# A chunked delta rule on compact 32x32 tiles instead of 128x128 tiles

**Trace summary.** One profiled execution on the slowest core, in us unless ns is written; L12 is line 12 of the kernel. 1 busy time (PEld: TensorE's weight loads), 2 busy tenths in 40 slices (PEclk: granted clock), 3 DMA queues, 4 the chain that ended last, 5 costly groups with the idle time before them and its releaser, 6 DMA issues.

```text
span 946.5 us, 9896 instructions; the slowest of 8 cores (933.9 to 946.5 us)
## 1 busy us (share of the span) xinstructions
PE 826.9 (87%) x3779; PEld 442.8 (47%) x3779; DVE 457.6 (48%) x899; ACT 323.7 (34%) x488; POOL 96.6 (10%) x112
## 2 busy tenths in 40 slices
PE   5788888946999797998899978898999989789998
PEld 2477855422444333564344433475444445543443
DVE  1165522164786263663588354453343226944322
ACT  1353201300466312453346630443502235534121
POOL 0064600020100000100100000200100032100000
PEclk9777955776999898999999989999799987999999
DMA  7940000000000000000000000200000000000000
GB/s 179 267 138 2 1 1 1 0 0 1 0 1 1 1 0 1 1 1 1 0 1 1 1 1 0 90 1 1 1 0 1 0 1 1 1 1 1 0 1 11
DMA packets 10404, 16.79 MB, mean 18 GB/s; under 512 B 3890, under 2 KB 6964, under 8 KB 9844
## 3 DMA queue, kind: packets, MB, share of 16 engines
q1 hardware_dynamic: 10356, 16.16, 6.0%
HBM read 15.89 MB, written 0.26 MB: 17 GB/s over the span
## 4 chain that ended last, share of the span: by engine, by line
PE 63%; DVE 13%; issue 5%; ACT 4%; POOL 1%; POOLq 0%; ACTq 0%; DVEq 0%; PEldq 0%
PE banks L640 58%; DVE work L1588 5%; ACT work L2026 1%; ACT L2026 1%; PE banks L784 1%; POOL work L2401 1%; PE banks L675 1%; PE banks L744 1%; ACT sq L2026 1%; DVE hT L1466 1%; PE banks L790 0%; DVE delta L1918 0%; PE banks L660 0%; ACT km L2026 0%; POOLq L603 0%
## 5 line engine op out<-in xcount | busy, mean ns | idle before, releaser
L2026 ACT ACTIVATE work<-banks 128x512 f32<-128x512 f32 (+8 forms) x266 | 175.9, 679 | 281.0 <-PE banks L640 273.7
L640 PE MATMUL banks<-work,weights 128*128 128x512 f32 (+3 forms) x440 | 213.0, 612 | 7.3 <-DVE work L1798 2.3
L640 PE MATMUL banks<-delta 128*128 128x128 f32 (+7 forms) x700 | 120.7, 359 | 19.8 <-DVE delta L1918 5.9
L640 PEld LDWEIGHTS banks<-work,weights 128*128 128x128 f32 (+2 forms) x440 | 80.7, 193 | 105.6 <-issue 87.6
L1588 DVE TENSOR_REDUCE work<-banks 128x1 f32<-128x512 f32 (+3 forms) x192 | 113.3, 621 | 28.6 <-PE banks L640 27.4
L640 PEld LDWEIGHTS banks<-delta 128*128 128x128 f32 (+2 forms) x700 | 91.2, 223 | 48.3 <-issue 27.9
L640 PE MATMUL banks<-km,qs 128*128 128x512 f32 (+5 forms) x224 | 95.2, 451 | 7.9 <-DVE work L1588 2.7
L1856 DVE TENSOR_TENSOR work<-work,banks 128x512 f32<-128x512 f32 x64 | 44.0, 688 | 100.5 <-ACT work L2026 76.9
L640 PE MATMUL banks<-hT,weights 128*128 128x512 f32 x156 | 82.4, 638 | 2.0 <-ACT work L2026 1.2
L640 PE MATMUL banks<-qa,km 128*128 128x512 f32 (+5 forms) x256 | 72.0, 375 | 0.4
L640 PE MATMUL banks<-work 128*32 128x512 f32 (+8 forms) x778 | 66.9, 404 | 4.0 <-ACT work L2026 3.8
(11 more groups left out here) (259 smaller groups left out, 802.2 us busy)
## 6 DMA issues: line engine op xcount, KB each, us to landing
weights<-in_mo_gate SPq DMA_DIRECT2D x1, 2048.0 KB
weights<-in_mo_up SPq DMA_DIRECT2D x1, 2048.0 KB
weights<-in_mo_down SPq DMA_DIRECT2D x1, 2048.0 KB, 8.3
weights<-in_ff_w SPq DMA_DIRECT2D x1, 1024.0 KB
delta<-in_de_taps SPq DMA_DIRECT2D x1, 768.0 KB, 6.9
delta<-in_levels SPq DMA_DIRECT2D x1, 320.0 KB, 5.5
delta<-in_band_qk SPq DMA_DIRECT2D x1, 320.0 KB
delta<-in_band_kq SPq DMA_DIRECT2D x1, 320.0 KB
```

Of the source, the lines that this page charges most:

```text
L640: return pe.matmul(o, lhsT, rhs, start=start, stop=stop, skip_group_check=True)
L2026: return act.activation(o, i, fn, **k)
```

**Timings so far.**

| | before |
|---|---|
| median of 3 runs | 947.19 us (946.91 to 948.2) |
| span of the profiled execution, slowest core | 946.5 us |
| spans of the 8 cores | 933.9 to 946.5 us |
| busy PE / DVE / ACT / POOL | 826.9 / 457.6 / 323.7 / 96.6 us |
| chain that ended last, by engine | PE 63%, DVE 13%, issue 5%, ACT 4%, POOL 1% |
| granted TensorE clock 120 to 160 us | 0.50 to 0.56 |
| granted TensorE clock 60 to 80 us | 1.00 |

**Reference program.**

```python
q = silu(_causal_dwconv(x @ Wq, conv_q))        # k and v alike
beta = sigmoid(x @ Wb)
fs, fl = _fir(vh, fir_short), _fir(vh, fir_long)    # 3 and 31 taps
...
def _delta_rule_chunkwise(q, k, v, beta, chunk=32):
    q = _l2norm(q)
    k = _l2norm(k)
    v = v * beta[..., None]
    kb = k * beta[..., None]
    q, k, v, kb = map(rs, (q, k, v, kb))         # to chunks of 32 tokens
    tri = jnp.triu(jnp.ones((chunk, chunk), bool), 0)
    T = jnp.where(tri, 0.0, -(kb @ jnp.swapaxes(k, -1, -2)))
    for i in range(1, chunk):
        T = T.at[..., i, :].add(jnp.einsum('...j,...jl->...l', T[..., i, :], T))
    T = T + jnp.eye(chunk, dtype=T.dtype)
    u = T @ v
    w = T @ kb
    def step(S, xs):
        qi, ki, ui, wi = xs
        attn = jnp.where(fmask, 0.0, qi @ jnp.swapaxes(ki, -1, -2))
        u2 = ui - wi @ S
        oi = qi @ S + attn @ u2
        return (S + jnp.swapaxes(ki, -1, -2) @ u2, oi)
    S, o = jax.lax.scan(step, S0, (mv(q), mv(k), mv(u), mv(w)))
```

**Patch.**

- The convolution is now one matmul per projection; ScalarE multiplies by the last tap, and VectorE adds the other three with a scalar-tensor-tensor operation each. The joined weights and their 768 KB load are gone; the masks are 32 columns wide.
- Grams are 32x32 per head and chunk, in two orientations (128 matmuls), laid out compactly as 128x512 over all 64 pairs of head and chunk; the inverse is done in one pass of four doublings. The right operand of each product is spread into block-diagonal tiles, whose zeros GpSimd writes once at the start. The matmuls for all own scores (64) stand ahead of the doublings.
- The state is a compact 128x32, one head per 32 partitions, and every chunk's state is kept. `spread_w` and `spread_k` are block-diagonal weights. Outputs (124 matmuls) are taken behind the scan instead of in it.
- Of the 32 later FIR taps, 8 are issued ahead of and beside the levels, and the other 24 after the mask of the own scores.

```diff
@@ -196,7 +194,7 @@
...
-    a["de_taps"] = np.stack([n(s + "conv_" + c).T for c in "qkv"]).reshape(1, -1).repeat(P, 0)
+    a["de_taps"] = np.concatenate([n(s + "conv_" + c) for c in "qkv"], 1)
@@ -339,41 +338,37 @@
...
+        X = A.take(NT, DH, CHUNK)
...
+        spread_X = A.take(NT, DH, CHUNKS, CHUNK)
+        spread_Y = A.take(NT, CHUNKS, DH, CHUNK // 2)
...
+        spread_w = A.take(NC, DH, CHUNK)
+        spread_k = A.take(NC, DH, DK)
...
+        gram_joins = A.take(LEVELS, L)
...
@@ -519,7 +514,30 @@
...
+        def upper(ap, n):
+            s = 1 << n
+            return ap.rearrange("p a (b k) -> p a b k", k=2 * s)[:, :, :, 0:s]
+        def packed(ap, n):
+            return ap.rearrange("p (a b k) -> p a b k", a=NC, k=1 << n)
+        def rows_of(n):
+            return slice(32 * n, 32 * (n + 1))
+        blocks_X = spread_X.rearrange("p t h c k -> p (t h) c k")
+        tiles_X = X.rearrange("p t h k -> p (t h) k")
+        AHEAD, BESIDE = 4, 1
+        def join(engine, n):
+            return engine.tensor_tensor(gram_joins[:, n, :].rearrange("p (a k) -> p a k", k=CHUNK), gram_T.rearrange("p t h k -> p (t h) k"),
+                                        bc(joins[n], 1, NC), ALU.mult)
@@ -1250,12 +1268,9 @@
             def solve(kind):
...
                 for c in range(3):
...
+                    mm(banks[:, c, :], dw["de_w"][:, c * P:(c + 1) * P], h).then_inc(sig["conv_ready"], 1)
+                mm(banks[:, 3, :], dw["de_wb"], h).then_inc(sig["conv_ready"], 1)
                 fill(FILL_SOLVE[0])
...
                 for x in range(2):
@@ -1269,92 +1284,99 @@
                     for t in range(NT):
                         m = pe.transpose(s1[:, x, t * P:(t + 1) * P], rs_x[:, x * NT + t, :], ident[:, :])
...
+                pe.wait_ge(*due("beta_step", 1))
+                pe.wait_ge(*due("qk_done", 2))
+                def grams(held_in, left, right):
+                    for t in range(NT):
+                        for c in range(CHUNKS):
+                            for n in range(DH):
+                                r, tok = rows_of(n), slice(t * P + c * CHUNK, t * P + (c + 1) * CHUNK)
+                                m = mm(banks[rows_of(c), held_in[n], t * CHUNK:(t + 1) * CHUNK], left[r, tok], right[r, tok])
+                    m.then_inc(sig["gram_ready"], 1)
+                def own_scores():
+                    for c in range(NC):
+                        for n in range(DH):
+                            r, tok = rows_of(n), slice(c * CHUNK, (c + 1) * CHUNK)
+                            m = mm(banks[r, HEADS + n, tok], k_T[r, tok], q_T[r, tok])
+                    m.then_inc(sig["at_ready"], 1)
+                def turn_X():
+                    for t in range(NT):
+                        m = pe.transpose(banks[:, TURN, t * P:(t + 1) * P], X[:, t, :, :].rearrange("p h k -> p (h k)"), ident[:, :])
+                    m.then_inc(sig["xt_ready"], 1)
+                grams(range(HEADS, HEADS + DH), kb_T, k_T)
+                pe.wait_ge(*due("qk_done", 3))
+                grams(TURNED_GRAM, k_T, kb_T)
+                pe.wait_ge(*due("xa_ready", 1))
+                pe.wait_ge(*due("gram_done", 2))
+                turn_X()
                 pe.wait_ge(*due("qk_done", 4))
...
+                for src, bank in ((kb_T, STATE_TERM), (vb_T, UPDATE)):
                     for t in range(NT):
...
+                        m = pe.transpose(banks[:, bank, t * P:(t + 1) * P], src[:, t * P:(t + 1) * P], ident[:, :])
                     m.then_inc(sig["tok_ready"], 1)
...
+                own_scores()
+                for n in range(1, LEVELS + 1):
+                    half = CHUNK // 2
+                    pe.wait_ge(*due("xb_ready", 4 * n))
+                    pe.wait_ge(*due("joined", n))
+                    for t in range(NT):
+                        for x in range(DH):
+                            m = mm(banks[rows_of(x), PAIR, t * CHUNKS * half:(t + 1) * CHUNKS * half],
+                                   gram_joins[:, n - 1, (t * DH + x) * CHUNK:(t * DH + x + 1) * CHUNK],
+                                   upper(spread_X[:, t, x, :, :], n))
+                    m.then_inc(sig["y_ready"], 1)
+                    pe.wait_ge(*due("yb_ready", 4 * n))
+                    pe.wait_ge(*due("xt_done", n))
+                    if n == 1:
+                        pe.wait_ge(*due("tok_done", 2))
+                    for t in range(NT):
+                        for c in range(CHUNKS):
+                            m = mm(banks[rows_of(c), UPDATE, t * DH * half:(t + 1) * DH * half], XT[:, t, c, :],
+                                   spread_Y[:, t, c, :, :].rearrange("p h k -> p (h k)"))
+                    m.then_inc(sig["z_ready"], 1)
+                    if n < LEVELS:
+                        pe.wait_ge(*due("xa_ready", n + 1))
+                        turn_X()
+                pe.wait_ge(*due("xb_ready", 4 * (LEVELS + 1)))
+                for src, bank in ((kb_tok, PAIR), (vb_tok, UPDATE)):
+                    for t in range(NT):
+                        for x in range(DH):
+                            m = mm(banks[rows_of(x), bank, t * P:(t + 1) * P], src[:, t, rows_of(x)],
+                                   spread_X[:, t, x, :, :].rearrange("p c k -> p (c k)"))
+                    m.then_inc(sig["wu_ready"], 1)
+                pe.wait_ge(*due("kb_done", 4))
+                for c in range(NC):
+                    if c == 0:
+                        pe.wait_ge(*due("ub_ready", 1))
+                    else:
+                        if c == 1:
+                            pe.wait_ge(*due("wb_ready", 4))
+                        pe.wait_ge(*due("S_ready", c))
+                        at = (c % 2) * DK
+                        mm(banks[:, STATE_TERM, at:at + DK], spread_w[:, c, :, :].rearrange("p h k -> p (h k)"), states[:, c, :])\
+                            .then_inc(sig["ws_ready"], 1)
+                        pe.wait_ge(*due("u2_ready", c))
+                    if c < NC - 1:
+                        mm(banks[:, TURN, 0:DK], spread_k[:, c, :, :].rearrange("p h k -> p (h k)"), u2[:, c, :], start=(c == 0),
+                           stop=False).then_inc(sig["su_ready"], 1)
+                pe.wait_ge(*due("at_masked", 1))
+                for c in range(NC):
+                    tok = slice(c * CHUNK, (c + 1) * CHUNK)
+                    if c:
+                        for n in range(DH):
+                            r = rows_of(n)
+                            mm(banks[r, HEADS + n, tok], states[r, c, :], q_T[r, tok], start=False, stop=False)
+                    for n in range(DH):
+                        r = rows_of(n)
+                        m = mm(banks[r, HEADS + n, tok], u2[r, c, :], within[r, c, :], start=(c == 0), stop=(c == NC - 1))
@@ -1861,61 +1879,89 @@
...
             def solve(kind):
...
+                for c in range(3):
+                    dve.wait_ge(*due("acc_ready", c + 1))
+                    for back in range(1, CONV):
+                        if back > 1:
+                            dve.wait_ge(*due("conv_step", 3 * c + back - 1))
+                        tap = CONV * c + CONV - 1 - back
+                        dve.scalar_tensor_tensor(qkv_s[:, c, back:L], banks[:, c, 0:L - back], conv_w[:, tap:tap + 1],
+                                                 qkv_s[:, c, back:L], ALU.mult, ALU.add).then_inc(sig["conv_step"], 1)
+                dve.wait_ge(*due("beta_raw", 1))
                 dve.tensor_scalar(beta_t, beta_t, 0.5, 0.5, ALU.mult, ALU.add).then_inc(sig["beta_step"], 1)
...
                 dve.tensor_copy(rs_x.rearrange("p a (h n) -> p (a h) n", h=DH), bc(rs_y[:, :], 2, DK)).then_inc(sig["rsx_ready"], 1)
...
+                dve.wait_ge(*due("beta_step", 1))
                 dve.tensor_tensor(k_T, qkv_s[:, 1, :], s1[:, 1, :], ALU.mult).then_inc(sig["qk_done"], 1)
...
                 dve.wait_ge(*due("qk_done", 1))
                 dve.tensor_tensor(kb_T, k_T, beta_t, ALU.mult).then_inc(sig["qk_done"], 1)
...
+                dve.tensor_tensor(q_T, qkv_s[:, 0, :], s1[:, 0, :], ALU.mult).then_inc(sig["qk_done"], 1)
+                dve.wait_ge(*due("silu_ready", 3))
+                dve.tensor_tensor(vb_T, qkv_s[:, 2, :], beta_t, ALU.mult).then_inc(sig["qk_done"], 1)
+                gram = banks[:, HEADS:HEADS + DH, 0:P].rearrange("p h (t k) -> p t h k", t=NT)
+                everywhere = lambda ap: ap.unsqueeze(1).unsqueeze(1).broadcast_to([P, NT, DH, CHUNK])
+                dve.wait_ge(*due("gram_ready", 1))
+                dve.tensor_tensor(X, gram, everywhere(below_diagonal), ALU.mult).then_inc(sig["x_step"], 1)
+                dve.wait_ge(*due("x_step", 1))
+                dve.tensor_tensor(tiles_X, tiles_X, bc(eye, 1, NC), ALU.add).then_inc(sig["xa_ready"], 1)
+                dve.wait_ge(*due("xa_ready", 1))
+                dve.wait_ge(*due("gram_done", 2))
+                join(dve, 0).then_inc(sig["joined"], 1)
...
```

(159 more changed lines are left out.)

228 lines of the change are left out of this document (33 added, 195 removed).

**After the run.** Change in run time: -4.6%.

The changed kernel takes 903.85 us, the median of 4 runs (901.5 to 905.32), against 947.43 us for the kernel before in the same comparison. The ratio is 0.9536, with a 95% interval of 0.9518 to 0.9553: 43.6 us or 4.6% faster.

What follows compares the result with a forecast made beforehand. No engine was taken as full from tap join to mix; TensorE's short dependent matmuls wait for VectorE evictions. Shorter front, inverse and scan start the mix near 131 instead of 163.5 us: 947 - 32 = 915 us, range 902 to 930.

Steps and rivals of the forecast that it cites:

- The front, forecast 12 us earlier.: Before the grams: tap join and most four-tap matmuls gone, nine VectorE tap operations instead; first gram near 33 us, from 45.64.
- 192 small matmuls at 0.08 to 0.12 us.: Inverse stage: 32x32 matmuls for two grams and the scores, priced from 32 short matmuls in 2.57 us; 15 to 23 us.
- Four levels, 28 us; turning and products, 10 us.: One-pass inverse: four levels of 6 to 7.5 us each; then turning it, two products and their evictions add 10 us.
- The scan, 15 steps of 1.7 us, 25 us.: After the inverse, from near 91 us: 15 steps of four narrow hops, 25 us against 43 us for 16 steps before.
- The outputs, 12 to 14 us,: Behind the scan: 124 output matmuls, 12 to 14 us, then two evictions, 1.4 us; delta output there near 131 us.
- A second chain, of filter sums on GpSimd, ends as late.: After the inverse: 24 GpSimd additions take 35 us, from about 94 to 129 us; a still shorter scan would gain nothing.
- Nothing behind the mix changes.: After the mix start, near 131 instead of 163.5 us, nothing changes, so 947 - 32 = 915 us.

**Why the prediction was right in sign and range, and too small by a quarter.**

The main cause of the measured gain is that the delta stage reaches its mix 47.7 us earlier (162.6 to 114.9 us, medians of the cores), and the largest single part is the number of doubling levels in sequence. The kernel before went through eight, in two passes; the changed one goes through four. With the four levels run twice, and nothing else changed, the mix started 19.0 us later, four times the 4.74 us of a level. With the convolution's taps alone put back on TensorE it started 4.8 us later. With the scan's state alone widened to 128 columns it started 6.9 us later, of which about 4 us are the width and the rest mostly a memset and a copy that this run needed. The other 20 us or so are the rest of the earlier front, the shorter level (7.2 us before, 28.7 us for the four of the second pass, against 4.74), one set of evictions instead of two, and the outputs taken in one go; they were read from the two traces and not isolated, so this share of the gain is argued and not shown. 11.0 us of idle gaps among the small matmuls stand against them.

- *The front, forecast 12 us earlier.* The first gram came 10.9 us earlier (44.9 to 34.0 us). With the taps alone put back on TensorE it came at 39.9 us. So 5.9 us were the taps. The other 5 us were read only, on the slowest core of each kernel: before, 12 transposes and their evictions stood between the last product and the grams (42.1 to 45.6 us), and the norm began 1.6 us later.
- *192 small matmuls at 0.08 to 0.12 us.* This is the step that failed, the price of a small matmul. The forecast took it from a row with 32 matmul instructions in 2.57 us, on all 128 rows of the array. That row is 16 products, as each is two instructions, so it gives 0.16 us for a product and not 0.08. The 32x32 products cost 0.023 us, a quarter of the lowest price forecast. With neighbours put on the same 32 rows and columns of the array, the distance between two instructions was 32 ns instead of 11.6 and a product cost 0.064 us: the different parts of the array had been working at the same time. (The output bank then stays the same too, which was not tested apart; the doubling levels, which write one bank and still start an instruction with twice the columns every 34 ns, speak against it.) The Trainium skill, page "TensorEngine Tiling (Array Packing)", section "Key Properties", says that tiles operate independently and can load weights and multiply in parallel; the trace agrees, with these 32 and 11.6 ns.
- *The stretch with these 192 products took the time that was forecast, and that was luck:* 19.4 us from the first gram to the end of TensorE's last stop (34.15 to 53.53 us), where 15 to 23 us had been given for the matmuls alone. Two errors cancelled, the price that was too high and a wait that the forecast did not have. TensorE was idle for 9.7 us of the stretch, waiting for nothing that the profile shows. With the later weights' loads held back until that stretch was over, the idle time fell from 11.0 to 1.9 us on the median core and the mix started 12.1 us earlier, 2 us of it through a higher granted clock in the levels. The instructions come in over the DMA engines, behind those loads: during the stretch the DMA view shows 3 packets of about 16 KB in the instruction queue among 2198 of weights. The Trainium skill, page "Runtime: NRT & Kernel Launch", section "Instruction fetch mechanics", describes blocks of 256 instructions that the sequencer fetches by a DMA queue of its own, "mostly hidden". The size agrees with the trace: from the first stop to the second there are 96, 12 and 20 matmul instructions with as many weight loads, 256 in all, and from the second to the third 127 with 128 loads. "Mostly hidden" does not agree here, with 9.7 us of stops, where instructions are 12 ns apart and the DMA engines are 0.9 to 1.0 busy.
- *Four levels, 28 us; turning and products, 10 us.* They took 16.7 us (54.22 to 70.92) and 6.7 us. The hops on the other engines were within the forecast, 2.6 us a level; each group of 16 matmuls took 1.08 us, not 1.9, by the same price.
- *The scan, 15 steps of 1.7 us, 25 us.* 27.5 us, 1.84 us a step. Width was rightly blamed: with the state at 128 columns a step took 2.32 us. *The outputs, 12 to 14 us,* took 4.0 us: the price again.
- *A second chain, of filter sums on GpSimd, ends as late.* Right. The 24 sums took 33.7 us (35 forecast) and ended 3 us behind the delta output; with four of them moved beside the levels the mix started 2.7 us earlier, though the sums themselves had lost 5.6 us. So the outputs' 9 us of error could not have brought the mix forward by themselves: it starts with the later of the two chains, and the sums began at 79.9 us, 14 us earlier than forecast, because the levels ended earlier. Both had to move.
- *Nothing behind the mix changes.* True of the code, and within 3 us of the slowest core's time behind the delta stage's last addition (740.9 and 738.0 us). The median core lost 3.5 us there; on the one core looked at, a stretch with the same work took 101.9 us at a granted clock of 0.93 where it had taken 98.3 at 1.00. The slowest core also lost 5.9 us in the mix (42.1 to 48.0 us). Neither was foreseen.

In sum, 32 us were forecast and 43.6 measured. The mix started at 114.9 us, 16 us earlier than forecast: on the slowest core the scan began at 77.6 us instead of 91, and the outputs took 9 us less. About 4 us of this do not show in the whole. The two profiled executions, the longest of four before and the shortest of four after, are 46.8 us apart and the medians of the executions 43.6, so 3 us are spread between executions and the rest lies between cores.

**What to carry to other kernels.**

A chain of dependent steps through several engines is made shorter by having fewer of them, at full length per step; so widen a pass over all independent tiles before making its operations narrower. Matmuls on 32 rows and 32 columns are to be issued so that neighbours use different parts of the array; how much this gives depends on whether the instructions arrive fast enough, and here it was 0.6 us. Where hundreds of them come in a row, look what the DMA engines do at that time: bulk loads that nobody needs yet are better issued behind them. When a chain gets shorter, look for the one beside it that started at the same event; here filter sums on GpSimd became the last to finish.

**What the runs showed of the hardware.**

- Two matmul instructions of 32x32 started 11.6 ns apart on changing rows of the array and changing banks at half clock (160 in 1.86 us), and 32 ns apart on the same tile and bank (160 in 5.16 us).
- TensorE stopped for 4.63 us behind 320 matmul and weight load instructions while loads ran at about 320 GB/s, and for 1.70 us at the same place with no load running. Behind the scan, again without loads, it was 0.50 us.
- A VectorE to TensorE to VectorE hop with 32 columns took 0.92 us, with 128 columns 1.16 us (half a scan step each, 1.84 and 2.32 us): 96 columns more cost 0.24 us, so the fixed part is the larger one.
- With TensorE busy for 66 us ahead of the mix instead of 130, its granted clock stayed at 0.50 (1.2 GHz) nearly all of the way from 30 to 110 us, where the kernel before had stretches at 1.00. A doubling level took 4.74 us at 0.50 and 3.8 to 3.9 us at 0.98, the latter on one core of the run with the later loads held back.
